# A software-pipelined graph kernel: the middle of its step sequence as a loop, and written out

## What was changed

The function that lays out each engine's steps no longer makes a loop. All 35 steps are emitted one after the other with constant step numbers, for each of the engines that call it. What a step does is the same; its semaphore targets and its DRAM addresses become constants where they were reckoned from the loop's register.

```diff
         def run(eng, step):
 
-            for t in range(4):
-                step(0, t)
-            with eng.Fori(4 // UNROLL, (PAIRS - 4) // UNROLL) as i:
-                for c in range(UNROLL):
-                    step(i, c)
-            for t in range(PAIRS - 4, PAIRS + 3):
+            for t in range(PAIRS + 3):
                 step(0, t)
```

## The program it belongs to

```python
def graph_net(x, adj, W):                       # W: (256, 512)
    deg = jnp.sum(adj, axis=-1, keepdims=True)
    agg = jnp.einsum('bij,bjf->bif', adj, x) / jnp.maximum(deg, 1e-6)
    return relu(jnp.einsum('bnf,of->bno', jnp.concatenate([x, agg], axis=2), W))

def hypergraph_conv(x, adj, W, b):
    H = (adj != 0).astype(x.dtype)
    w = adj.reshape(N, -1)[:, :C]               # first row of adj
    xw = jnp.einsum('ncd,hd->nch', x, W)
    Dn = 1 / jnp.einsum('nce,ne->nc', H, w)     # 0 where the sum is 0
    Be = 1 / H.sum(axis=1)                      # 0 where the sum is 0
    m = Be[:, :, None] * jnp.einsum('nce,nch->neh', H, xw)
    return Dn[:, :, None] * jnp.einsum('nce,neh->nch', H, m) + b

x = layernorm(x + graph_net(x, adj, W0))
h = relu(hypergraph_conv(x, adj, W1, b1))       # W1: (512, 256)
h = layer_norm(h, gamma, beta)
y = hypergraph_conv(h, adj, W2, b2) + x         # W2: (256, 512)
out = layernorm(x + y)
```

## Where the time went without the edit

| What | Before |
|---|---|
| Median of three runs | 430.96 us |
| The profiled execution: its time, its span | 430.08 us, 428.3 us |
| TensorE (PE) matmuls, busy | 416.4 us (97%) |
| TensorE weight loads (PEld), busy | 386.0 us (90%) |
| VectorE (DVE), busy | 380.0 us (89%) |
| ScalarE (ACT), busy | 289.6 us (68%) |
| GpSimd (POOL), busy | 226.9 us (53%) |
| Chain that ended last: share of PE | 94% |
| Instruction queues q8 and q14 | 21 packets, 0.25 MB |

### Its profile

The page is one execution under the profiler, slowest core; times in us unless marked ns, Lnnn a source line. Parts: engine busy times, 40 slices in busy tenths (PEclk is TensorE's granted clock), DMA queues, the critical chain, the costliest instruction groups (busy, mean ns, idle before and its releaser), DMA issues.

```text
span 428.3 us, 10106 instructions
## 1 busy us (share of the span) xinstructions
PE 416.4 (97%) x3007; PEld 386.0 (90%) x3007; DVE 380.0 (89%) x1228; ACT 289.6 (68%) x689; POOL 226.9 (53%) x334
## 2 busy tenths in 40 slices
PE   7999999999999999999999999999999999999992
PEld 5799999999999999999999999999999999999991
DVE  3787899999999999999999999999999999999885
ACT  4784677676677767667677766767766676776572
POOL 1445655555565554555554555565446556544541
PEclk9999999999999999999999999999999999999997
DMA  7421323354233342432235431334434434321002
GB/s 224 119 59 41 51 63 64 87 88 83 57 74 58 72 86 86 81 64 60 61 77 86 86 82 50 71 54 86 86 86 76 55 78 49 63 38 38 26 25 77
DMA packets 44063, 30.71 MB, mean 72 GB/s; under 512 B 6909, under 2 KB 43530, under 8 KB 44042
## 3 DMA queue, kind: packets, MB, share of 16 engines
q1 hardware_dynamic: 42954, 29.28, 33.0%
q10 hardware_dynamic: 1088, 1.18, 0.9%
HBM read 22.03 MB, written 8.42 MB: 71 GB/s over the span
## 4 chain that ended last, share of the span: by engine, by line
PE 94%; ACT 2%; DVE 1%; DMA 1%; issue 1%; POOL 0%; POOLq 0%; ACTq 0%; DVEq 0%
PE bank L996 47%; PE bank L1093 22%; PE bank L1008 6%; PE bank L1071 6%; PE bank L970 3%; PE bank L1029 3%; PE bank L1107 2%; PE bank L986 2%; DMA adj_sb<-in_adj_dram 1%; PE bank L989 1%; PE bank L898 0%; PE bank L927 0%; PE bank L921 0%; ACT w2g L504 0%; DVE wab_low L609 0%
## 5 line engine op out<-in xcount | busy, mean ns | idle before, releaser
L395 POOL TENSOR_TENSOR rstd<-veps,minus_half 128x2 f32<-128x2 f32 x64 | 45.4, 710 | 109.9 <-DVE veps L694 109.8
L483 ACT ACTIVATE h<-bank,vec_cols 128x256 f32<-128x256 f32 x128 | 53.8, 471 | 45.6 <-PE bank L996 45.6
L306 POOL TENSOR_TENSOR h_sq<-h_sq 128x256 f32<-128x256 f32 x62 | 44.5, 739 | 49.3 <-ACT h_sq L491 49.3
L1093 PE MATMUL bank<-w2c_high,h_high 128*128 128x258 f32 x256 | 68.4, 293 | 0.2 <-ACT h_high L487 0.2
L1093 PE MATMUL bank<-w2c_low,h_high 128*128 128x258 f32 x256 | 65.3, 282 | 0.0
L699 DVE TENSOR_TENSOR h_low<-h,h_high 128x512 fp32r<-128x512 f32 x64 | 44.4, 694 | 14.5 <-ACT h_high L487 11.5
L996 PE MATMUL bank<-u_t_high,w1t_low 128*128 128x256 f32 x256 | 51.6, 283 | 0.0
L996 PE MATMUL bank<-u_t_low,w1t_high 128*128 128x256 f32 x256 | 51.5, 283 | 0.0
L996 PE MATMUL bank<-u_t_high,w1t_high 128*128 128x256 f32 x256 | 51.4, 282 | 0.0
L1093 PEld LDWEIGHTS bank<-w2c_high,h_high 128*128 128x128 f32 x256 | 48.7, 190 | 0.5 <-DVE q_sb L710 0.4
L520 ACT ACTIVATE yb_high<-bank 128x256 fp32r<-128x256 f32 x64 | 24.6, 385 | 36.2 <-PE bank L996 34.0
(11 more groups left out here) (118 smaller groups left out, 1116.6 us busy)
## 6 DMA issues: line engine op xcount, KB each, us to landing
x_sb<-in_x_dram SPq DMA_DIRECT2D x32, 256.0 KB, 5.0
out_dram<-out_sb SPq DMA_DIRECT2D x32, 256.0 KB, 4.8
adj_sb<-in_adj_dram SPq DMA_DIRECT2D x30, 128.0 KB, 4.5
hub_sb<-in_adj_dram SPq DMA_DIRECT2D x30, 128.0 KB, 4.8
dn_wide<-dn_rows SPq DMA_DIRECT2D x30, 128.0 KB, 3.7
w_raw<-in_L_gnn_W_dram ACTq DMA_DIRECT2D x2, 512.0 KB, 3.8
w_raw<-in_L_gnn_W_dram SPq DMA_DIRECT2D x1, 512.0 KB, 4.3
dn_rows<-dn SPq DMA_DIRECT2D x30, 1.0 KB, 4.6
```

What stands on the lines that cost most here:

```text
L306: ops.tensor_tensor(h_sq2[:, b], h_sq[:, 2 * b], h_sq[:, 2 * b + 1], ALU.add).then_inc(s_h_sq2, 1)
L395: nc.gpsimd.tensor_tensor(rstd, veps[:, :], minus_half[:, :], ALU.pow).then_inc(s_rstd, 1)
L483: nc.scalar.activation(h[:, m], z_banks(i, c)[b][:, (m % 2) * 2 * P:(m % 2 + 1) * 2 * P], ACT.Relu, bias=b1_col[:, m:m + 1]).then_inc(s_h, 1)
L1093: last = mm(ps_q[g][:, 0:D + 2], h_split[part][:, m, g, :], w2c[other][:, m, :], start=((part, m, other) == (HIGH, 0, HIGH)), stop=((part, ...
```

## Forecast, written ahead of the run

The prediction took TensorE, busy for 97% of the span, to bound the kernel. It subtracted the five turns' 0.82 us from 430.96 us to get 430.1 us, a gain of 0.2%, with a range of 428.9 to 431.5 us.

## Measured

The kernel needs nearly the same time, 0.35% less.

The kernel with all steps written out takes 429.01 us against 430.94 us before (medians of 22 runs each). The ratio is 0.9965 with a 95% interval of 0.9955 to 0.9976: 1.0 to 1.9 us faster, with 1.5 us or 0.35% in the middle (the medians alone differ by 1.93 us). The runs of before lie between 429.72 and 432.41 us, those of after between 428.65 and 431.11 us. Both spreads are larger than the gain, and this becomes part of the story.

What follows compares the result with a forecast made beforehand.

Steps and rivals of the forecast that it cites:

- The gaps at the loop's turns: On TensorE, at the y products opening steps 8, 12, 16, 20 and 24: excesses of 0.82 us together should go.
- Code fetched ahead of the engine: Queue q8: 10 code packets become about 23, fetched ahead of the engines, with no visible cost.
- The feared stop at every packet's border: TensorE, rival: 13 further packets each stop it about 0.16 us, 2.1 us in all, giving 432.2 us; slower's chance 0.11.
- the band of 0.3%: Whole kernel: time within 0.3% of before, chance 0.80; faster by more had 0.09, slower by more 0.11.
- nothing else on the path shrinks: Rest of the path: other engines' branches lie off the chain and step work is unchanged, so no gain beyond 0.82 us.
- The base of the sum: Whole kernel before the change: 430.96 us, from which the 0.82 us was subtracted.

## Looking back

### Why the prediction was right about the loop's turns and short by the rest

**What the change is worth: 0.74 us of TensorE's loop turns and 0.28 us at the end.** The prediction put the time at 430.1 us, with a range of 428.9 to 431.5 us. The measured 429.01 us lies in the range, but only 0.1 us above its lower edge and 1.1 us below the forecast. With a start that holds TensorE busy until its clock is up, the loop on all engines took 438.29 us and the written-out kernel 437.27 us, each within 0.4 us in all its executions. TensorE alone written out took 437.55 us, so its own turns are 0.74 us of the 1.02; the other four engines' loops are the other 0.28 us. The plain kernels agree: the fastest of their 22 runs are 429.72 and 428.65 us, 1.07 us apart.

**The gaps at the loop's turns: right, and so is their place.** The prediction read five excesses of 0.13 to 0.20 us, together 0.82 us, from the first product after each turn back, and expected them to go. They went: each of these products takes 2.81 us after the change, and the stretch from step 8 to step 28 fell from 250.69 to 249.87 us. Under the paced start, which holds TensorE busy first, the five came to 0.67 us in the trace. With TensorE alone in the loop the excesses were there, with TensorE alone written out they were not, so branches of other engines have no part in them.

**Code fetched ahead of the engine: right for TensorE.** The prediction scaled the 10 packets of code of queue q8 to about 23 and expected them to cost nothing. There are 25, of 16 KB each, and the steps from 2 to 28 all take 12.49 or 12.50 us. The queue is TensorE's: with TensorE alone written out q8 had 25 packets and q14, the other queue of code, its old 11; with TensorE alone in the loop they had 10 and 22. Nor did the turns of before fetch anything: from 107 to 368 us, which holds all five turns, its trace has no code packet on either queue, where after has 16 and 15. The feared stop at every packet's border (2.1 us) did not happen. That rival's 432.2 us was 0.29% above the kernel before, so it lay inside the band of 0.3% and not, as its chance was given, in that of slower kernels. The page "Runtime: NRT & Kernel Launch" of the Trainium skill, in "Instruction fetch mechanics", says that fetching runs sequentially by itself and that crossing into the next block is mostly hidden; for TensorE the trace agrees. It also says that a taken branch forces a fetch when its target is not in the engine's buffer. Here the turns cost 0.12 to 0.25 us (in the kernel before, under the paced start, and with the moved code) without any fetch in the trace, so that is what a turn cost whose code, as far as the trace shows, was still there.

**The step that failed: "nothing else on the path shrinks".** The prediction set the branches of the other engines aside because they lie off the chain. The end of the program was the exception. In the kernel before, an 8 KB packet of code fell 0.96 us after the last store's issue and took 309 ns, and the store took 2.46 us to SyncE's last wait. In the kernel after there is no code packet at the end and the store takes 2.18 us. Everything has stopped by then except this store, so whatever delays one of its packets delays the kernel. The packet is not SyncE's code: with SyncE alone written out it stayed, and the time was 438.31 us. Nor is it ScalarE's: 48 more instructions there, in the paced start, left it at 0.96 us. With the loops kept and VectorE's and GpSimd's code moved by 40 instructions the packet was gone from the end and the store took 2.18 us. So it belongs to one of these two engines, and where it falls is a matter of where their code stands, not of the loop. In that kernel the time was 438.36 us all the same, because 0.32 us were lost in two steps behind the loop, and 0.17 us more at the turns. The 0.28 us that the change gained at the end is thus owed to where the code happened to fall.

**The base of the sum was a mixture.** The prediction subtracted its 0.82 us from 430.96 us, the median of three runs. The runs of the kernel before lie between 429.72 and 432.41 us, and the same kernel, measured in three further sets of seven runs, had medians of 430.02, 431.12 and 429.99 us. By the two traces, what moves it is TensorE's clock at the start: eight transposes took 1.10 us in the profiled execution of before and 1.97 us in that of after, and the way to step 2 took 35.83 and 37.84 us with the same instructions. With the paced start this spread of 2.7 us fell to 0.08 us for the loop. The page "TensorE: Matmul & The Clock Gate" of the Trainium skill, in "Part 1: The HAM clock gate (the "warmup" mystery)", says that the moment of the rise depends on the phase of the clock gate when the kernel starts, and that the same kernel shows different numbers of slow matmuls from run to run. The two traces agree: their starts hold the same instructions, and the clock was up by 6.2 us in one and between 12 and 13 us in the other.

**What is left of the measured 1.5 us.** The change accounts for 1.02 us. That lies just at the lower edge of the measured interval of 1.0 to 1.9 us. The remaining 0.5 us fit with the executions of after having met an early rise of the clock more often (14 of its 22 runs lie within 0.7 us of its fastest, 8 of 22 for before). The kernel before has such runs near its fastest in changing shares too: 11 of 21 in the three further sets, whose medians lie up to 1.1 us apart. So 0.5 us can be the draw of one set. Whether it was luck, or the written-out program tends to start at a better moment, stays open: no run separates the two. A time within 0.3% of before was given a chance of 0.80. The change's own 1.02 us is 0.24% and lies within it; the measured 0.35% lies outside by the share that is not explained. As a sum for the change itself 0.82 us was too small by 0.20 us: the end's 0.28 us was missing, and the turns gave 0.74 us. The rest of the way down to 429.01 us, the larger part of the miss, is no term of the sum; its likely cause is when the clock rose in the two sets of runs. So it says nothing for or against the prediction's mechanism.

### What to carry to other kernels

Read the cost of a loop at its turns, from the first operation of each turn on the engine that bounds the kernel: 0.12 to 0.25 us per turn on TensorE here, some 0.3% of a turn of 50 us, and the other engines' turns added nothing to TensorE's steps here. At the very end only the last store is left, and it is worth looking whether other transfers, code packets included, fall among its packets. Where a kernel's runs spread by more than the change is worth, find what spreads them and hold it still in both kernels (here a busy stretch of TensorE until its clock is up); four runs of each kernel then told 0.3 us apart, where 22 runs of each plain kernel left the gain open by 0.9 us.

### What the runs showed of the hardware that was not expected

The written-out program fetched 0.41 MB of TensorE's and 0.18 MB of other engines' code without a visible stop in steps 2 to 28. A single 8 KB packet of code cost 0.28 us where it met the last store. And a few dozen harmless instructions at the start of two engines moved such costs about: 0.28 us less at the end, 0.32 us more behind the loop and 0.17 us more at the turns.
